# Outer products of keys and values moved from GpSimd to VectorE

### Which function is being tuned?

```python
x = x + _L0_attn_ref(xn, ...) + _L0_ffn_ref(xn, ...)     # layer 0
# inside _L0_attn_ref, per head:
def fwd_step(S, inp):
    rt, kt, vt, wt = inp
    S = jnp.exp(wt)[..., None] * S + kt[..., None] * vt[..., None, :]
    return (S, jnp.einsum('bhk,bhkv->bhv', rt, S))
def bwd_step(S, inp):
    rt, kt, vt, wt = inp
    y = jnp.einsum('bhk,bhkv->bhv', rt, S)
    S = jnp.exp(wt)[..., None] * (S + kt[..., None] * vt[..., None, :])
    return (S, y)
y = (y_f + y_b)
# inside _L0_ffn_ref: W3 (silu(W1 x) * (W2 x)) of the two chosen experts, weighted by their scores
x = x + _L1_attn_ref(xn, ...) + _L1_ffn_ref(xn, ...)     # layer 1
```

### What does the change do?

The outer product moves from GpSimd's stream to VectorE's. It is made between the sum of the two ways of group n and its weighing, for group n + 1; the first ahead of the loop. The small addition that GpSimd did before each product goes. GpSimd's loop keeps the weight gathers and the low halves of the second layer's weights. The loads of value rows stand at later steps of SyncE's stream.

```diff
@@ SyncE
                 for n in range(VR, NG):
-                    if s == max(0, 3 * n // 2 - 6):
+                    if s == max(0, (3 * (n - VR) + 2) // 2):
                         load_values(n)
@@ GpSimd
-            def outer(n):
-                c, q = GROUPS[n]
-                pool.wait_ge(unit_out, unit_end["k"])
-                pool.wait_ge(v_rep_in[n % VR], 16 * HC * (n // VR + 1))
-                if n >= 2:
-                    pool.wait_ge(scanned, 2 * VQ * (n - 1))
-                pool.tensor_tensor(holds_wait[:, 4 + n:5 + n], eps[:, 0:1], eps[:, 0:1], ALU.add)
-                pool.tensor_tensor(kv[:, n % 2], k[:, c].rearrange("p (o t) -> p o t", o=1).broadcast_to([P, VQ, T]),
-                                   v_rep[:, n % VR], ALU.mult).then_inc(kv_made, 1)
...
-            outer(0)
             for s in range(STEPS + 2):
-                for n in range(1, NG):
-                    if s == max(0, 3 * n // 2 - 3):
-                        outer(n)
                 j, odd = divmod(s + 3, 2)
                 if odd == 0 and E0 <= j < NJ:
                     gather_weights(j)
@@ VectorE
+            def outer(n):
+                if n >= NG:
+                    return
+                c, q = GROUPS[n]
+                dve.wait_ge(v_rep_in[n % VR], 16 * HC * (n // VR + 1))
+                if n >= 2:
+                    dve.wait_ge(scanned, 2 * VQ * (n - 1))
+                dve.tensor_tensor(kv[:, n % 2], k[:, c].rearrange("p (o t) -> p o t", o=1).broadcast_to([P, VQ, T]),
+                                  v_rep[:, n % VR], ALU.mult).then_inc(kv_made, 1)
...
                     sum_ways(n)
+                    outer(n + 1)
                     weigh(n)
...
             own.settle()
+            outer(0)
             for s in range(STEPS):
```

### Where does the old version spend its time?

How to read it: one execution, slowest core, us unless ns; L and a number is a source line. 1 busy time by engine, 2 the same in 40 slices (tenths; PEclk the granted TensorE clock), 3 DMA queues, 4 the chain that set the end, 5 groups by cost and what they waited for, 6 DMA issues and landing times. The chain is left out here.

```text
span 441.4 us, 5461 instructions; the slowest of 8 cores (425.2 to 441.4 us)
## 1 busy us (share of the span) xinstructions
PE 377.1 (85%) x1928; PEld 228.9 (52%) x1928; DVE 291.9 (66%) x423; ACT 154.8 (35%) x302; POOL 127.7 (29%) x112
## 2 busy tenths in 40 slices
PE   1757778799999995999899789239999999999997
PEld 1422236465666662666565467116444444867666
DVE  4879259999999998699745053466988335247012
ACT  1443362111212111202124353026456556174860
POOL 3466453233334345254408420623000000030000
PEclk9996699888888886788888899758999999999999
DMA  7994787699699549870795993200000000000001
GB/s 178 263 301 176 145 216 208 203 268 242 123 290 299 91 94 248 221 255 27 236 322 164 322 332 88 87 20 0 1 0 1 2 0 2 1 0 0 4 1 49
DMA packets 22107, 60.48 MB, mean 137 GB/s; under 512 B 6256, under 2 KB 12944, under 8 KB 20032
## 3 DMA queue, kind: packets, MB, share of 16 engines
q1 hardware_dynamic: 18864, 42.09, 35.9%
q0 software_dynamic: 2784, 17.70, 12.9%
q10 hardware_dynamic: 432, 0.34, 0.3%
HBM read 54.08 MB, written 6.03 MB: 136 GB/s over the span
## 5 line engine op out<-in xcount | busy, mean ns | idle before, releaser
L1048 PE MATMUL b_bank<-b_up_w,b_xgT 128*128 128x384 f32 (+2 forms) x300 | 92.7, 464 | 9.8 <-DMA b_up_w<-in_ffn_up,b_weight_row 9.3
L1048 PEld LDWEIGHTS b_bank<-b_up_w,b_xgT 128*128 128x128 f32 x300 | 61.1, 217 | 44.3 <-issue 21.2
L1074 PE MATMUL b_bank<-b_down_w,b_work 128*128 128x256 f32 x180 | 54.6, 437 | 0.3
L840 ACT ACTIVATE b_work<-b_bank 128x384 f32<-128x384 f32 (+1 forms) x30 | 13.9, 464 | 99.6 <-PE b_bank L1048 99.6
L696 DVE TENSOR_TENSOR_SCAN b_fwd<-consts,b_kv 128x512 f32<-128x512 f32 x32 | 40.1, 1253 | 3.5 <-ACT b_g L885 3.5
L1094 PE MATMUL b_bank<-b_fwd,b_key_sum 128*128 128x512 f32 x64 | 37.3, 714 | 3.9 <-DVE b_fwd L709 3.9
L1629 ACT ACTIVATE b_prob<-b_bank 128x384 f32<-128x384 f32 (+1 forms) x72 | 35.4, 541 | 14.5 <-PE b_bank L1811 14.3
L1074 PEld LDWEIGHTS b_bank<-b_down_w,b_work 128*128 128x128 f32 x180 | 34.7, 213 | 10.4 <-issue 6.1
L709 DVE TENSOR_TENSOR b_fwd<-b_fwd,consts 128x1024 f32<-128x1024 f32 x16 | 39.5, 2471 | 0.6
L501 POOL TENSOR_TENSOR b_kv<-consts,b_v_rep 128x1024 f32<-128x1024 f32 x16 | 39.4, 2461 | 0.0
L698 DVE TENSOR_TENSOR_SCAN b_bwd<-b_kv,consts 128x511 f32<-128x511 f32 x32 | 38.2, 1193 | 0.0
(11 more groups left out here) (255 smaller groups left out, 582.1 us busy)
## 6 DMA issues: line engine op xcount, KB each, us to landing
b_up_w<-in_ffn_up SPq DMA_DIRECT2D x8, 1408.0 KB, 9.9
b_v_rep<-scratch_v SPq DMA_DIRECT2D x128, 64.0 KB, 3.5
b_down_w<-in_ffn_down SPq DMA_DIRECT2D x8, 768.0 KB, 11.9
b_v_rep<-in_ffn_up SPq DMA_DIRECT2D x4, 768.0 KB, 13.1
scratch_xg<-b_zeros SPq DMA_DIRECT2D x1, 1920.0 KB, 14.3
b_xg<-scratch_xg SPq DMA_DIRECT2D x15, 128.0 KB, 3.6
scratch_yg<-b_work SPq DMA_DIRECT2D x15, 128.0 KB
ffn<-in_ffn_down SPq DMA_DIRECT2D x1, 1536.0 KB, 15.8
```

What stands on the lines that cost most here:

```text
L1048: ins = pe.matmul(ps[:, to:to + size], xgT[:, j % 2, c], up_w[:, j % NW, c, first:first + size], start=c == 0, stop=c == C2 - 1)
L1074: ins = pe.matmul(bank[6][:, 0:D], hidT[0:size, j % 2, m], down_w[0:size, j % NW, m], start=m == 0, stop=m == HT0 - 1)
```

### How fast was the old version?

| What | Before |
|---|---|
| median of 3 runs | 440.4 us (439.97 to 442.43) |
| profiled execution, its own time / span | 443.09 us / 441.4 us (core 2) |
| spans of the cores in it | 425.2 to 441.4 us; core 1: 440.9 us |
| busy on core 2: PE / DVE / ACT / POOL | 377.1 / 291.9 / 154.8 / 127.7 us |
| mean granted TensorE clock, core 1 / core 2 | 0.922 / 0.875 |
| core 1, DVE busy at 105 to 125, 125 to 145 and 145 to 165 us | 19.90 of 20 us in each |
| core 1, DVE busy at 165 to 185 and 205 to 225 us | 13.88 and 12.98 of 20 us |
| core 2, granted clock at 105 to 165 us | 0.81 |

### What happened to the run time?

The kernel now needs 5.5% less time.

The changed kernel takes 417.6 us (median of 4 runs, 413.64 to 417.73) against 440.77 us before (also a median of 4); the ratio is 0.9448, with a 95% interval of 0.9385 to 0.951. It is 23 to 24 us faster. The ratios here leave out executions in which one die was throttled more than the other, the medians do not, and the profiled execution before was such a one (cores 2 and 3 at a mean granted clock of 0.88, the others at 0.92 to 0.94), so the two profiles are compared on cores 1 and 4.

What follows compares the result with a forecast made beforehand. VectorE was taken to set the loop's pace on a core with a good clock. Gains of 10.7 us on VectorE and 12 us from earlier gathers, less 2 us at the staging, about 20 us, gave 420 us, range 409 to 432.

Steps and rivals of the forecast that it cites:

- VectorE sets the pace of the loop, and part of its busy time is waiting: Expert-and-scan loop, core 1: VectorE busy 19.90 of 20 us; sums take 3.45 us beside GpSimd's product, weighings 1.23 us alone.
- Net -10.7 us on VectorE: VectorE in the loop: 16 added products cost 19.7 us, while 30.4 us of slowing beside GpSimd's product go.
- About 12 us from earlier gathers: GpSimd's up-weight gathers go out some two steps earlier; most of TensorE's 19.4 us wait goes, counted as about 12 us.
- The terms simply add: Whole kernel: VectorE's gain, the earlier gathers' gain and the staging loss were summed as 10.7 + 12 - 2, about 20 us.
- About 2 us back at the staging of the second layer's weights: Loop's end: the last outer product comes later and the next layer's first staging load waits for it, costing about 2 us.
- The sum of about 20 us: Whole kernel: 10.7 us from VectorE plus 12 us from earlier gathers, less 2 us at the staging.
- TensorE at a granted clock of 0.81 limits the gain on core 2: Core 2: TensorE's own work at a granted clock of 0.81 limits the gain there; no size given.
- The way to a slower kernel: VectorE's product waits for value rows behind weight loads, and ScalarE stalls at the staging: about 446 us; chance of slower 0.06.

### Why was the prediction right, and where it missed?

I had forecast 420 us, in a range of 409 to 432 us, and 417.6 us were measured. The main cause of the gain is that GpSimd's outer product cost twice: the weight gathers stood behind it in GpSimd's queue, and VectorE's operations stood still while it ran. With the gathers alone moved ahead, and the products left on GpSimd, the kernel took 428.45 us (ratio 0.9723). With the products alone moved, and the gathers held as late as before, it took 436.4 us (ratio 0.9794). Both together give 417.6 us (ratio 0.9448).

- **VectorE sets the pace of the loop, and part of its busy time is waiting: right.** Before, in 14 of the 16 groups on core 1, one of the two 128x1024 operations took 3.3 to 3.5 us and the other about 1.22 us; after, all but one of the 48 take about 1.22 us. Putting a product that nobody reads back on GpSimd made the same operations long again and took the time from 417.6 to 444.48 us. That rules out that they were waiting for the product's data or buffer. The Trainium skill, page "SBUF — State Buffer", section "🔬 SBUF: two separate sides", says that VectorE and GpSimd share one pair of ports under a lock which the first to start keeps for its whole instruction, an operation of VectorE with two inputs in SBUF being subject to it against a GpSimd operation that reads SBUF. The trace agrees: on core 1 before, GpSimd's product ran from 92.97 to 95.37 us, and the weighing that began at 93.00 us ended at 96.45 us.
- **Net -10.7 us on VectorE: right in kind, near in size.** The operations that this sum counted (sums, weighings and products) gave -8.9 us on core 1. The scans, which it left out, gave another -3.9 us, so that all five lines went from 150.8 to 138.0 us, -12.8 us. Before, the first scan had met an outer product (2.49 us in place of 1.2 us) and another scan GpSimd's staging operation, which prepares the second layer's weights (4.06 us). In the changed kernel that staging operation meets a sum, which costs 2.3 us that the forecast did not count.
- **About 12 us from earlier gathers: right, but by a guess.** The 12 us were a discount on the 19.4 us that core 1 waited, the most of the eight cores, and no row gave the discount. TensorE's waits for gathered up weights were 4.2 to 19.4 us a core before and 1.1 to 6.6 us after, and the earlier gathers alone were worth 12 to 13 us.
- **The terms simply add: this step missed.** Each cause hid part of the other. The mean span of the eight cores, over the 3 to 13 executions that each ratio uses, shows it with less noise than the slowest core:

  | Mean span of the 8 cores (lowest and highest) | Gathers late | Gathers early |
  |---|---|---|
  | products on GpSimd | 435.0 us (433.5 to 438.5) | 423.8 us (423.7 to 424.1) |
  | products on VectorE | 428.0 us (426.4 to 429.9) | 410.4 us (409.5 to 411.1) |

  Alone, the gathers give 11.2 us and the products 7.0 us; together they give 24.6 us, some 6 us more than the sum. With the gathers alone moved, VectorE stayed full, its standing still beside GpSimd's product included (19.90 of 20 us from 145 to 205 us, core 4), though TensorE's waits for gathered up weights were down to 0 to 2.7 us a core. With the products alone moved, the wait for gathered weights rose from 13.6 to 18.4 us on average on cores 4 to 7, and VectorE fell to 16.2 to 16.9 of 20 us. By the ratios the surplus is within the noise: 2.1% and 2.8% against 5.5%, with intervals of about 0.9 points either way.
- **About 2 us back at the staging of the second layer's weights: right in kind, too small.** ScalarE's wait for them rose, from between 1.4 and 16.3 us a core to between 14.3 and 19.4 us. From the end of the last weighing to the first gather of the experts' results, cores 4 to 7 took 37.1 us on average, both in the kernel before and with the gathers alone moved; in the three kernels with the products on VectorE (the changed one, the one with held gathers, the one with the added product that nobody reads) they took 40.3 to 41.4 us. So 3 to 4 us came back there; that the staging is the whole reason was not shown, as no run moved it alone. A second cost stood in the forecast with nothing: VectorE makes the first product ahead of the loop, and the first scan began at 65.3 in place of 63.9 us (average of the same cores).
- **The sum of about 20 us: close in part by luck.** From the first scan to the last weighing those cores took 168.4 us before and 141.6 us after, 26.8 us less where 22.7 us were counted, and 4.6 us came back where 2 us were counted. The two misses offset each other.
- **TensorE at a granted clock of 0.81 limits the gain on core 2: it did not show there.** In the execution after, that core's clock was 0.91 to 1.00 through the loop, and VectorE was busy 19.97 of 20 us at 105 to 185 us. It looks like the limit in the execution with the products moved and the gathers held: core 1 had a clock of 0.81 from 85 to 225 us, and from 105 us on TensorE was busy for 18.25 of each 20 us or more, VectorE for 13.1 to 18.3 us.
- **The way to a slower kernel** was VectorE waiting for value rows that queue behind the large weight loads, and ScalarE stalling at the staging, to about 446 us, a figure that was not worked out. The first did not happen: VectorE's products on core 1 had one wait, 3.5 us ahead of the loop, and that was for ScalarE. The second did, as told above, but for far less than the gain.

### What carries over to other kernels?

Ask what an offloaded operation holds up, not only what it takes off. Here a 2.42 us product on GpSimd lengthened a VectorE operation by 2.2 us, more than the 1.22 us that VectorE needs to do the product itself; two durations of one shape in the same trace, 1.22 and 3.45 us, were the sign. And where one queue both computes and issues transfers, look at what each transfer stands behind: letting the gathers go without waiting for a computation that they did not need was worth 12 to 13 us alone. Where two limits lie close together, removing one uncovers the other, so trying each alone understates both: 11.2 and 7.0 us of mean span alone were 24.6 us together.

### What was not expected of the hardware?

Scans are held as well, and the operation that reads one input from PSUM is not. The timeline of core 1 before, where GpSimd prepares the second layer's weights (the staging), both engines:

```profile
229.88 3.55 POOL L524 TENSOR_TENSOR ffn<-b_v_rep,ffn 128x1536 f16<-128x1536 f32 x1 [14.68 <-ACT ffn L938]
230.45 4.06 DVE L698 TENSOR_TENSOR_SCAN b_bwd<-b_kv,consts 128x511 f32<-128x511 f32 x1
```

And core 1 after:

```profile
200.59 3.11 POOL L510 TENSOR_TENSOR ffn<-b_v_rep,ffn 128x1536 f16<-128x1536 f32 x1 [11.58 <-ACT ffn L936]
200.87 0.49 DVE L671 TENSOR_TENSOR b_work<-b_work,b_bank 128x320 f32<-128x320 f32 x1 [0.39 <-ACT b_work L838]
201.27 3.51 DVE L699 TENSOR_TENSOR b_fwd<-b_fwd,b_bwd 128x1024 f32<-128x1024 f32 x1
```

A scan of 1.19 us became one of 4.06 us, ending 1.08 us after GpSimd's operation. In the changed kernel the same staging operation met a sum, the one long one of the 48 (3.51 us). The product of gate and up, which reads one input from PSUM, ran right through it at its usual 0.49 us. That fits the Trainium skill, page "SBUF — State Buffer", section "Who interferes with whom": with at most one input in SBUF, and outside the modes that use two ports, VectorE does not contend with GpSimd. So delaying GpSimd's product until the scans would probably not have helped; that was not tried.

The hold goes both ways. On core 1 before, GpSimd's addition of a single column took 0.19 us at 81.97 us, beside a product of gate and up, and 1.14 us at 91.87 us, where it began 0.13 us behind a sum of 1.23 us and ended within 0.05 us of it.
